# Cross-attention prologue: last-key values fetched pair by pair, key weights in three transfers, another order of products, 28 transposes ahead of the first product

### What does this kernel compute?

```python
x = x + xattn(layernorm(x), ctx_768, mask, Wq, Wk, Wv, Wo)   # 16 heads of 32
x = x + attn(layernorm(x), ...)                              # causal-free self attention
x = x + ffn(layernorm(x), ...)                               # RMS norm, causal attention, MoE-scaled MLP

def xattn(x, context, mask, Wq, Wk, Wv, Wo):
    q, k, v = heads(x @ Wq), heads(context @ Wk), heads(context @ Wv)
    scores = where(mask, einsum('bhid,bhjd->bhij', q, k) * hd ** -0.5, -big)
    return merge(einsum('bhij,bhjd->bhid', softmax(scores), v)) @ Wo
```

### What does the change do?

- The last key's values come back pair by pair (`v_last_now[par]`, 128 KB a pair in four transfers): two pairs ahead of the loop, each later one after the store of the pair two before it. VectorE waits for them in `finish_heads`, and ahead of the loop only for the write `vlast_out`. The gate weights are split after the loop.
- The key weights arrive in three transfers, with three splits on ScalarE and VectorE, after the split of the last context rows. Each step of the first product waits for its own third.
- The four query blocks of the second half go to the banks `o0` and `o1`; GpSimd copies the first `q_now` after the first half's eviction.
- Value blocks 2 and 3 of pair 0 move behind the transposes of x tiles 6 and 7; the wait for `last_v_done` stands ahead of the second half's queries.
- TensorE transposes the identity 28 times into `tr0` ahead of its first product.

```diff
+WARM = 28
...
+        query_bank = [score_bank[0:2], out_bank]
...
-        v_last_all = sb("v_last_all", [P, NB, P])
+        v_last_now = [sb(f"v_last_now{i}", [P, 2, P]) for i in range(2)]
...
+            def load_last_values(t, par):
+                q = 2 * t + par
+                for a in range(4):
+                    sp.dma_start(v_last_now[par][32 * a:32 * a + 32],
+                                 vlast_dram[bass.ds(2 * q, 2), a, :].unsqueeze(0).to_broadcast([SEQ, 2, P])
+                                 ).then_inc(vlast_in[par], 16)
...
             sp.dma_start(last_raw[:], ctx_last).then_inc(last_in, 16)
-            sp.dma_start(wk_raw[:], wk).then_inc(w_in[0], 16)
+            for c in range(CC):
+                sp.dma_start(wk_raw[:, c, :], wk[:, c, :]).then_inc(wk_in[c], 16)
             load_pair(0, 0)
...
             sp.wait_ge(vlast_out, 16)
-            for a in range(4):
-                sp.dma_start(v_last_all[32 * a:32 * a + 32],
-                             vlast_dram[:, a, :].unsqueeze(0).to_broadcast([SEQ, NB, P])
-                             ).then_inc(vlast_in, 16)
+            for par in range(2):
+                load_last_values(0, par)
...
                     store_heads(t, par)
+                    load_last_values(t + 1, par)
...
             for bank in range(2):
-                pool.wait_ge(q_done[bank], 4)
+                pool.wait_ge(q_done[bank], 2)
             for par in range(2):
                 take_q(0, par)
+            for bank in range(2):
+                pool.wait_ge(q_done[bank], 4)
...
-            high_w(0, wk_raw[:], wk_s[0])
             act.wait_ge(last_in, 16)
             act.wait_ge(last_zero, 2)
             act.activation(last_s[0][:, :, 0:NB], last_raw[:], ACT.Copy).then_inc(w_hi, 1)
+            for c in range(CC):
+                act.wait_ge(wk_in[c], 16)
+                act.activation(wk_s[0][:, c, :], wk_raw[:, c, :], ACT.Copy).then_inc(w_hi, 1)
...
             copy_v(0, 0, 0)
-            copy_v(0, 0, 1)
             copy_q(0, 1)
             copy_q(0, 3)
             for t in range(HT, TILES):
                 high_xt(t)
+            copy_v(0, 0, 1)
             act.wait_ge(last_v_full, 1)
...
             def finish_heads(t, par):
 
                 q = 2 * t + par
                 dve.wait_ge(exp_done, 2 * q + 2)
+                dve.wait_ge(vlast_in[par], 64 * t + 64)
+                stand_alone(dve, passed_dve)
...
-                    v_last_all[:, bass.ds(2 * q, 2), :].rearrange("p b (g d) -> p (b g) d", g=4), ALU.mult))
+                    v_last_now[par][:].rearrange("p b (g d) -> p (b g) d", g=4), ALU.mult))
...
-            low_w(1, wk_raw[:], wk_s)
-            low_w(2, last_raw[:], last_s, NB)
+            low_w(1, last_raw[:], last_s, NB)
+            for c in range(CC):
+                dve.wait_ge(w_hi, c + 2)
+                dve.tensor_tensor(wk_s[1][:, c, :], wk_raw[:, c, :], wk_s[0][:, c, :].bitcast(F32), ALU.subtract
+                                  ).then_inc(w_lo, 1)
...
             copy_q(1, 2)
-            dve.wait_ge(vlast_in, 64)
-            dve.wait_ge(gate_step, 3)
-            dve.tensor_tensor(gate_s[1][:, :, 0:NE], shared.gate_raw[:], gate_s[0][:, :, 0:NE].bitcast(F32), ALU.subtract
-                              ).then_inc(gate_step, 1)
+            dve.wait_ge(vlast_out, 16)
...
-                    last = product(pe, score_bank[bank][:], [w[:, c, j * P:(j + 1) * P] for w in wq_s],
+                    last = product(pe, query_bank[h][bank][:], [w[:, c, j * P:(j + 1) * P] for w in wq_s],
...
             pe.wait_ge(ident_ready, 1)
-            pe.wait_ge(w_lo, 2)
+            for _ in range(WARM):
+                pe.transpose(tr[0][:, 0:P], ident[:], ident[:])
             for c in range(CC):
+                pe.wait_ge(w_lo, c + 2)
                 last = product(pe, score_bank[0][:], [s[:, c, :] for s in last_s], [w[:, c, :] for w in wk_s],
                                c == 0, c == CC - 1)
...
             transpose_x(3)
-            for i in range(1, 4):
-                values(0, 0, i)
-            pe.wait_ge(w_lo, 4)
+            values(0, 0, 1)
+            pe.wait_ge(w_lo, 6)
...
             transpose_x(7)
+            values(0, 0, 2)
+            values(0, 0, 3)
+            pe.wait_ge(last_v_done, 1)
             for j in range(4):
                 queries(1, j)
-            pe.wait_ge(last_v_done, 1)
```

More of the change, by code:

```diff
@@ L207, in cross_attention @@
         v_sb = [v_even, sb("v_odd", [P, 2, 2, D])]
-        v_last_all = sb("v_last_all", [P, NB, P])
+        v_last_now = [sb(f"v_last_now{i}", [P, 2, P]) for i in range(2)]
         passed_pool, passed_dve, passed_sp = sem("passed_pool"), sem("passed_dve"), sem("passed_sp")
         passed_pe = sem("passed_pe")
-        w_in = [sem(f"w_in{i}") for i in range(3)]
+        w_in = [sem(f"w_in{i}") for i in range(1, 3)]
+        wk_in = [sem(f"wk_in{i}") for i in range(CC)]
         w_hi, w_lo = sem("w_hi"), sem("w_lo")
@@ L217, in cross_attention @@
             sem("last_k_full"), sem("last_v_full"), sem("last_k_done"), sem("last_v_done"))
-        vlast_out, vlast_in = sem("vlast_out"), sem("vlast_in")
+        vlast_out, vlast_in = sem("vlast_out"), [sem(f"vlast_in{i}") for i in range(2)]
         ctx_in = [sem(f"ctx_in{i}") for i in range(2)]
@@ L272, in _ @@
                 load_x(t)
-            sp.dma_start(wv_raw, wv).then_inc(w_in[1], 16)
+            sp.dma_start(wv_raw, wv).then_inc(w_in[0], 16)
             for t in range(2, HT):
                 load_x(t)
-            sp.dma_start(wq_raw[:], wq).then_inc(w_in[2], 16)
+            sp.dma_start(wq_raw[:], wq).then_inc(w_in[1], 16)
             load_mask(0, 0)
             load_mask(0, 1)
-            sp.wait_ge(w_lo, 1)
+            sp.wait_ge(w_lo, 4)
             load_pair(0, 1)
@@ L283, in _ @@
                 load_x(t)
-            sp.wait_ge(w_lo, 4)
+            sp.wait_ge(w_lo, 6)
             for v in range(2):
@@ L437, in copy_q @@
                 act.wait_ge(q_full[1], 2 * h + j // 2 + 1)
-                act.activation(q_t[:, j, h * HALF:(h + 1) * HALF], score_bank[1][:], ACT.Copy).then_inc(q_done[1], 1)
+                act.activation(q_t[:, j, h * HALF:(h + 1) * HALF], query_bank[h][1][:], ACT.Copy).then_inc(q_done[1], 1)
             def high_w(n, raw, part):
@@ L447, in _ @@
             act.activation(last_s[0][:, :, 0:NB], last_raw[:], ACT.Copy).then_inc(w_hi, 1)
+            for c in range(CC):
+                act.wait_ge(wk_in[c], 16)
+                act.activation(wk_s[0][:, c, :], wk_raw[:, c, :], ACT.Copy).then_inc(w_hi, 1)
             act.wait_ge(ctx_in[0], 16)
             act.activation(ctx_s[0][0][:], ctx_raw[0][:], ACT.Copy).then_inc(first_hi, 1)
-            high_w(1, wv_raw, wv_s[0])
+            high_w(0, wv_raw, wv_s[0])
             copy_k(0, 0, 1)
-            high_w(2, wq_raw[:], wq_s[0])
+            high_w(1, wq_raw[:], wq_s[0])
             copy_k(0, 0, 3)
@@ L469, in _ @@
             act.wait_ge(vlast_out, 16)
-            act.wait_ge(shared.const_in, 64)
-            act.wait_ge(gate_step, 2)
-            act.activation(gate_s[0][:, :, 0:NE], shared.gate_raw[:], ACT.Copy).then_inc(gate_step, 1)
             def one_pair(t, par, nxt):
@@ L492, in _ @@
             one_pair(TILES - 1, 1, None)
+            act.wait_ge(shared.const_in, 64)
+            act.wait_ge(gate_step, 2)
+            act.activation(gate_s[0][:, :, 0:NE], shared.gate_raw[:], ACT.Copy).then_inc(gate_step, 1)
         @block.vector
@@ L552, in copy_q @@
                 dve.wait_ge(q_full[0], 2 * h + j // 2 + 1)
-                dve.tensor_copy(q_t[:, j, h * HALF:(h + 1) * HALF], score_bank[0][:]).then_inc(q_done[0], 1)
+                dve.tensor_copy(q_t[:, j, h * HALF:(h + 1) * HALF], query_bank[h][0][:]).then_inc(q_done[0], 1)
             def finish_heads(t, par):
@@ L588, in _ @@
             norm_stats(0)
-            low_w(3, wv_raw, wv_s)
+            low_w(5, wv_raw, wv_s)
             norm_stats(1)
@@ L596, in _ @@
             copy_k(0, 0, 2)
-            low_w(4, wq_raw[:], wq_s)
+            low_w(6, wq_raw[:], wq_s)
             dve.wait_ge(last_k_full, 1)
@@ L651, in _ @@
             one_pair(TILES - 1, 1, None)
+            dve.wait_ge(gate_step, 3)
+            dve.tensor_tensor(gate_s[1][:, :, 0:NE], shared.gate_raw[:], gate_s[0][:, :, 0:NE].bitcast(F32), ALU.subtract
+                              ).then_inc(gate_step, 1)
         @block.tensor
@@ L767, in _ @@
             transpose_x(1)
-            pe.wait_ge(w_lo, 3)
+            pe.wait_ge(w_lo, 5)
             values(0, 0, 0)
```

### What does the profiler show before the change?

The page is one execution under the profiler, slowest core; times in us unless marked ns, Lnnn a source line. Parts: engine busy times, 40 slices in busy tenths (PEclk is TensorE's granted clock), DMA queues, the critical chain, the costliest instruction groups (busy, mean ns, idle before and its releaser), DMA issues.

```text
span 933.2 us, 19140 instructions
## 1 busy us (share of the span) xinstructions
PE 839.2 (90%) x7462; PEld 655.9 (70%) x7462; DVE 445.5 (48%) x912; ACT 366.4 (39%) x750; POOL 348.4 (37%) x233
## 2 busy tenths in 40 slices
PE   5974999999999999975897997999979879889998
PEld 4853777777777777754775765888757657668886
DVE  5422444344444434346758287534353782855242
ACT  3212333333333333332474574424215646635250
POOL 3512344333333344206525534354235254244440
PEclk9996999999999999986999998999989999979999
DMA  6216111111111111103312212132432212112311
GB/s 255 68 32 134 44 43 42 42 42 42 43 52 70 46 42 42 52 7 119 112 48 68 68 65 72 46 136 68 145 106 91 78 38 99 59 46 68 113 46 46
DMA packets 27748, 66.14 MB, mean 71 GB/s; under 512 B 2736, under 2 KB 13104, under 8 KB 27568
## 3 DMA queue, kind: packets, MB, share of 16 engines
q1 hardware_dynamic: 27696, 65.42, 21.3%
HBM read 61.15 MB, written 4.26 MB: 70 GB/s over the span
## 4 chain that ended last, share of the span: by engine, by line
PE 34%; DVE 10%; issue 5%; ACT 3%; POOL 2%; POOLq 0%; DVEq 0%; ACTq 0%
PE proj L105 8%; PE proj L106 7%; PE proj L107 7%; PE s L107 2%; PE s L106 2%; PE s L105 2%; PE o L107 2%; PE o L106 2%; PE o L105 2%; DVE pr L1291 1%; ACT k_diag L1074 1%; PE tr L1461 1%; DVE pr_t L1294 1%; DVE c_den L1284 1%; DVE c_x_hat L1255 1%
## 5 line engine op out<-in xcount | busy, mean ns | idle before, releaser
L980 POOL TENSOR_TENSOR unit_lo<-raw,unit_hi 128x1024 fp32r<-128x1024 f32 x68 | 167.0, 2472 | 216.7 <-ACT unit_hi L1056 216.7
L105 PE MATMUL proj<-xt_s_hi,unit_hi 128*128 128x512 f32 (+1 forms) x272 | 107.1, 394 | 2.5 <-DVE act_buf L1348 1.6
L106 PE MATMUL proj<-heads_raw,unit_hi 128*128 128x512 f32 (+1 forms) x272 | 104.1, 383 | 0.0
L107 PE MATMUL proj<-xt_s_hi,unit_lo 128*128 128x512 f32 (+1 forms) x272 | 103.9, 382 | 0.0
L1056 ACT ACTIVATE unit_hi<-raw 128x1024 fp32r<-128x1024 f32 x68 | 69.3, 1052 | 62.5 <-PE o L107 47.5
L327 POOL TENSOR_SCALAR mask_bias<-mask_raw 128x514 f32<-128x514 uint8 x16 | 11.7, 729 | 191.2 <-DVE row_max L518 190.8
L105 PE MATMUL proj<-ctx_hi,wk_hi 128*128 128x512 f32 x192 | 80.2, 418 | 0.4 <-DVE k_even L502 0.4
L105 PE MATMUL proj<-wv_hi,ctx_hi 128*128 128x512 f32 x192 | 80.1, 417 | 0.1
L107 PE MATMUL proj<-ctx_hi,wk_lo 128*128 128x512 f32 x192 | 76.7, 399 | 0.0
L106 PE MATMUL proj<-ctx_lo,wk_hi 128*128 128x512 f32 x192 | 76.6, 399 | 0.0
L416 ACT ACTIVATE probs<-probs,exp_bias 128x257 f32<-128x257 f32 x128 | 63.5, 499 | 33.1 <-DVE exp_bias L523 33.1
(11 more groups left out here) (197 smaller groups left out, 1757.5 us busy)
## 6 DMA issues: line engine op xcount, KB each, us to landing
raw<-in_units SPq DMA_DIRECT2D x68, 512.0 KB, 3.4
ctx_raw<-in_ctx_main SPq DMA_DIRECT2D x16, 768.0 KB, 4.4
x_raw<-in_x SPq DMA_DIRECT2D x8, 256.0 KB, 4.5
v_last_all<-vlast_scratch SPq DMA_DIRECT2D x4, 512.0 KB, 9.5
heads_scratch<-heads_t SPq DMA_DIRECT2D x16, 128.0 KB, 1.7
heads_raw<-heads_scratch SPq DMA_DIRECT2D x2, 1024.0 KB, 6.1
res<-in_x SPq DMA_DIRECT2D x8, 256.0 KB, 4.3
out<-y SPq DMA_DIRECT2D x8, 256.0 KB, 3.3
```

The costliest lines, as they stand in the source:

```text
L105: pe.matmul(out, left[0], right[0], start=first, stop=False)
L106: pe.matmul(out, left[0], right[1], start=False, stop=False)
L107: return pe.matmul(out, left[1], right[0], start=False, stop=last)
L980: pool.tensor_tensor(lo[:, at, :], unit_raw[v], hi[:, at, :].bitcast(F32), ALU.subtract).then_inc(unit_ready, 1)
```

### How fast was the old version?

| | before |
|---|---|
| time, median of 3 | 933.77 us (933.27 to 934.76) |
| profiled execution: time, span | 935.01 us, 933.2 us |
| mean granted TensorE clock | 0.956 of full speed |
| TensorE busy | 839.2 us (90%) |
| VectorE, ScalarE, GpSimd busy | 445.5, 366.4, 348.4 us |
| TensorE busy in 0 to 20 us, 60 to 80 us | 10.40, 7.10 us |

### Faster or slower?

The kernel now needs 1.6% less time.

| | before | after |
|---|---|---|
| time, median | 934.26 us (933.27 to 937.29, 4 runs) | 918.96 us (916.88 to 921.24, 4 runs) |
| ratio, 95% interval | | 0.9835 (0.9811 to 0.9858) |
| profiled execution: time, span | 935.01, 933.2 us | 920.2, 918.4 us |
| mean granted clock | 0.956 | 0.959 |

The account below looks back on a forecast made before the run. TensorE, 90% busy, was taken to bound the kernel; 15.0 + 2.3 + 1.6 + 2.0 + 0.2 = 21.1 us gained gave 912.7 us, set at 912.0 for some vanishing slow products, 8 times in 10 between 908.5 and 915.5.

Parts of the forecast that it names:

- forecast 17.3 us: Loop entry: the 15.0 us VectorE wait goes, and the matmuls behind it run fast, 2.3 us more.
- the slow products: After the loop-entry wait: about ten products at 0.63 us, not 0.40; without the wait 2.3 us gained.
- The loop gains only four small transfer issues a pair on a queue with room: Loop: pair-by-pair read-back adds little; only holding VectorE over 1.4 us in each of 16 pairs would eat 21 us.
- The keys can begin near 10.9 us at the fast size: Start: first key product begins near 10.9 us, not 13.19; 2.3 us less perhaps 0.3, booked as 2.0.
- The 1.6 us for `x_t_lo` is covered: Prologue: moved value blocks fill this TensorE wait; a new ScalarE wait of about 1.4 us leaves 0.2 us gained.
- 3.8 booked: Start to first scores: 1.6 us for `q_now`, 2.0 for earlier keys, 0.2 for `x_t_lo`.
- 0.7 us of it: Prologue: slow products after the old `x_t_lo` wait vanish in some part, taking 912.7 us to 912.0.

### Why was the prediction right in direction and wrong in size?

The forecast was 912.0 us (908.5 to 915.5); the kernel took 918.96. The direction and the main cause were right: the 15 us gained are the long wait at the loop's entry. The 7 us missed are three waits that the change itself made or lengthened.

**Main cause of the gain: right, with a part left out.** In the kernel before, TensorE waited 15.0 us at the entry of the loop, because VectorE stood until a 2 MB read-back and the loads behind it had landed and the gate weights were split:

```profile
81.24 0.23 ACT L472 ACTIVATE gate_hi<-gate_raw 128x32 fp32r<-128x32 f32 x1 [16.51 <-DMA bo_all<-in_bo]
81.57 0.19 DVE L626 TENSOR_TENSOR gate_lo<-gate_raw,gate_hi 128x32 fp32r<-128x32 f32 x1 [19.47 <-ACT gate_hi L472]
...
88.35 0.63 PE L107 MATMUL proj<-ctx_hi,wk_lo 128*128 128x512 f32 x1
...
89.19 0.40 PE L106 MATMUL proj<-ctx_lo,wk_hi 128*128 128x512 f32 x1
```

With the values fetched pair by pair and the gate split moved behind the loop this wait is zero, and so are the slow matmuls behind it: forecast 17.3 us, and the first store of heads came 17.2 us earlier (104.39 to 87.23 us). The prediction cited rows from the start of the kernel for the slow products; the ten behind the wait are there as it said, at 84.8 to 89.2 us. With this part alone added to the old kernel it took 916.36 us; the rest of the change added nothing that can be measured.

The prediction laid the gain to the smaller read-back and did not mention the gate split. The landings show that both were needed. In the kernel before, the last transfer of the read-back landed at 79.3 us, so with the gate split moved alone VectorE would still have stood until then. With this part alone in the old kernel, the last of the small loads landed at 74.5 us, and VectorE had begun on the first scores at 65.2. An estimate from these landings is that either half by itself would have left 9 us or more of the wait; no run has one half by itself.

**"The loop gains only four small transfer issues a pair on a queue with room": the step that failed in the loop.** The steady loop does have room: from the second store of heads to the end it took 806.6 us, 807.3 before. Its first context load did not. SyncE issues it after the last query is evicted, behind the read-back and four loads of constants, at 73.7 us (75.1 before). The old 15 us hole hid that; with the hole gone the second pair needs the split context at 88.1 us, and GpSimd delivered it at 89.7. The 1.8 us wait and the slow matmuls after it made the second pair 24.6 us long, against 21.6 for a later one. With the four loads issued ahead of the read-back it was 21.2 us, and the time 915.6 us.

The end of the hole does not make this wait by itself. With the pair-by-pair read-back and the moved gate split alone the same four loads stood ahead of the context, but the last query was evicted 3.1 us earlier, the context was issued at 69.4 us, and TensorE did not wait. The later queries of the whole change are the other half of the cause. About 1.4 us of the loss are the slow matmuls, and they did not follow each time: three other kernels of this case, the whole change with one edit each, have the same wait (1.5 to 2.0 us), a granted clock of 1.00 behind it and a second pair of 23.1 us.

The wait for `q_now`, the queries that GpSimd copies for the first scores, was booked as a gain of 1.6 us, and it did go. The first scores came no earlier (65.75 us, 65.65 before), because the start of the kernel gave nothing and the loss at `x_hat`, both below, took as much.

**"The keys can begin near 10.9 us at the fast size": failed.** I took the time at which the split context was ready (10.9 us) from the old trace, and overlooked that the change itself alters the transfers ahead of it. With the key weights in three transfers the context of pair 0 landed at 9.3 us, not 7.6; its low part `ctx_lo` was ready at 12.6. The 28 transposes had made the first product fast (0.39 us a matmul) and TensorE was done with it sooner, so it idled 3.1 us, and the next eight matmuls were slow (0.63 us). The granted clock reads 0.64 of full speed for 12 to 15 us, a mean between its two levels, 1.2 and 2.4 GHz. Gain booked 2.0 us, measured none: the transposed x is split at 23.7 us in both kernels. With the key weights in one transfer again the keys began at 11.0 us at the fast size, the transposed x was split at 21.2 us, and the time was 913.97 us.

**"The 1.6 us for `x_t_lo` is covered": the wait moved and grew.** TensorE's wait for the low part of the transposed x was to be filled with two value blocks moved there. The new wait booked for ScalarE behind the moved value blocks was 1.4 us and measured 1.2. What I did not see: with the value blocks gone from ahead of the queries, VectorE reaches `x_hat` of tile 6 at 43.9 us, while GpSimd still subtracts `ctx_lo` of the next pair (42.8 to 46.2 us). Before, the two had missed each other by 0.1 us, which was luck:

```profile
44.35 3.52 POOL L343 TENSOR_TENSOR ctx_lo<-ctx_raw,ctx_hi 128x1536 fp32r<-128x1536 f32 x1
48.01 1.01 DVE L542 TENSOR_SCALAR x_hat<-x_raw,mean_var,rstd 128x512 f32<-128x512 f32 x2
```

Now this `x_hat` took 2.62 us and not 0.55. TensorE waited 2.9 us and not 0.9, and the transposes and the first value matmuls behind were slow. With GpSimd's split held back until `x_hat` was done, all `x_hat` took 0.55 us, the first scores came at 62.0 us and not 65.7, and the time was 914.09 us.

Two kinds of VectorE instruction met GpSimd's `ctx_lo`, and each ended shortly after it. `x_hat` took 2.62 us instead of 0.55 (until 46.56 us, GpSimd until 46.21). In the old kernel with only the new read-back and the moved gate split, `last_part`, a product of the last key's weights and values with two SBUF inputs, took 2.61 us instead of 0.37 (until 85.77 us, GpSimd until 85.49). The Trainium skill, "SBUF — State Buffer", section "Who interferes with whom", names a mechanism: VectorE and GpSimd share a pair of ports as an exclusive lock. VectorE contends for it in its 2-port modes, which `tensor_scalar` (here `x_hat`) can enter, and, against a GpSimd operation that reads SBUF, with an operation of two SBUF inputs. The runs agree for both kinds, since each started while GpSimd read SBUF; they do not show which mode VectorE was in.

**The sum.** With the three losses put right together the kernel took 910.7 us, against 912.0 forecast. Its first scores came 6.1 us earlier than in the kernel before (3.8 booked), and the stretch from there to the second store of heads was 17.5 us shorter (17.3 booked). So the booked gains were there, and what was missed are the three waits. About 1.4 us of the surplus ahead of the first scores is most likely chance: the profile before had slow matmuls at 50 to 60 us that the old kernel with only the new read-back and the moved gate split, unchanged up to there, did not have. The prediction had counted on 0.7 us of it. Put right one at a time, each loss gave 3 to 5 us off 919, in sum more than the 8.3 us of all three together, so these single figures are not to be added. The measured time fell outside the range because the range allowed for no such wait.

### What carries over to other kernels?

A long wait hides every load and split that is late by less than it: before a hole is booked as gain, check which transfers are issued just behind its release and when the next stage needs them. Ask also of each thing that the waiting engine waits for whether it alone would keep the hole open. A time read from the old trace ("ready at 10.9 us") holds only if nothing ahead of it moves; follow what the change puts in front of it on the same queue. When work moves earlier on VectorE, look at what GpSimd runs at that new time.

### What did the runs show that was not expected?

- With the 768 KB of key weights in three transfers, all DMA traffic at 5 to 7 us was 205 to 304 GB/s in four profiles and the context behind landed at 9.2 to 10.0 us; with one transfer it was 382 to 397 GB/s and 7.6 to 7.7 us, also in four.
- 28 transposes made the first product fast (0.39 us a matmul, 0.63 without them). After 3.1 us without work the next eight matmuls ran at 0.63 us; after 0.9 us, with the key weights in one transfer, they ran at 0.40 from the second on.
- The granted clock does not tell the speed of the first matmuls: in the kernel before it reads 1.00 from 0 to 20 us, and the first product ran at 0.63 us a matmul from 9.2 to 13.2 us.
- Beside GpSimd's `ctx_hi`, which has one input and takes 4.09 us, the product `last_part` ended 3.5 us after `ctx_hi` began in four kernels (0.48 to 1.05 us long, and 0.37 when nothing met it). It was held there too, but not to the end that the trace gives for `ctx_hi`.
